# Second expert layer: down products taken from rounded halves, with the splitting given to three engines

## The diff under test

In the second layer alone, both operands of the down product are now split. ScalarE copies the unit's 768 columns of down weights to an f32r high half (`high_d`) and the activation to an f32r high half (`copy_a`, as before but rounded); VectorE subtracts for the activation's low half (`low_a`); GpSimd subtracts for the weights' low half (`low_d`); TensorE takes nine f32r matmuls of 256 columns where it took three f32 ones. The four semaphores of the up weights become two, with counts to match.

```diff
+            if resident:
+                aT = [sb(f"aT{i}", [P, 2, len(cks), P], F32R) for i in range(2)]
+                Wd = [sb(f"Wd{i}", [P, 2, len(cks) * D], F32R) for i in range(2)]
+                d_high, d_low, a_low = (self.sem(pre + n) for n in ("d_high", "d_low", "a_low"))
...
                     def product_D(n, j, s):
-                        ex = expert_of(pe, s)
-                        pe.wait_ge(a_ready, n + 1)
                         if j % 2 == 0 and not first(s, 1):
                             pe.wait_ge(y_read, s)
-                        for c, (c0, cw) in enumerate(cks):
-                            mm = pe.matmul(ps[:, BY, 0:D], aT[j % 2][0:cw, c, :], down(ex, j, c, cw),
-                                           start=j % 2 == 0 and c == 0, stop=j % 2 == 1 and c == len(cks) - 1)
+                        if resident:
+                            pe.wait_ge(a_low, n + 1)
+                            pe.wait_ge(d_low, n + 1)
+                            parts = [(i, w, c) for i, w in ((0, 0), (0, 1), (1, 0)) for c in range(len(cks))]
...
+                        for m, (i, w, c) in enumerate(parts):
+                            cw = cks[c][1]
+                            rhs = Wd[j % 2][0:cw, w, c * D:(c + 1) * D] if resident else down(ex, j, c, cw)
+                            mm = pe.matmul(ps[:, BY, 0:D], aT[j % 2][0:cw, i, c, :], rhs,
...
+                    def high_d(n, j, ex):                          # ScalarE
+                        if not first(n, 2):
+                            act.wait_ge(D_done, n - 1)
+                        act.sem_inc(self.carried, 1)
+                        act.copy(Wd[j % 2][:, 0, :], raw(act, ex, j, DN)).then_inc(d_high, 1)
...
                         if not first(n, 1):
                             copy_a(n - 1, (j + 3) % 4)
+                        if resident:
+                            high_d(n, j, expert_of(act, s))
...
+                    def low_a(n, j):                               # VectorE
+                        e.wait_ge(a_ready, n + 1)
+                        full = len([1 for _, cw in cks if cw == P])
+                        low = e.tensor_tensor(aT[j % 2][:, 1, 0:full, :],
+                                              ps[:, BT + j % 2, 0:full * P].rearrange("p (c t) -> p c t", t=P),
+                                              aT[j % 2][:, 0, 0:full, :].bitcast(F32), ALU.subtract)
+                        if full < len(cks):
...
+                        low.then_inc(a_low, 1)
...
                     def unit(n, j, s):
                         ex = expert_of(e, s + 1, resident and exists(n + 2))
+                        if resident and not first(n, 1):
+                            low_a(n - 1, (j + 3) % 4)
                         gate(n, j)
...
                     def unit(n, j, s):                             # GpSimd
                         if j % 2 == 0 and exists(n + 2):
                             gather(s + 2, j // 2)
+                        if resident:
+                            low_d(n, j, s)
                         if j % 2 == 1 and not first(s, 1):
                             scatter(s - 1, (j // 2 + 1) % 2)
+
+                    def low_d(n, j, s):
+                        ex = expert_of(pool, s)
+                        pool.wait_ge(d_high, n + 1)
+                        pool.sem_inc(self.carried, 1)
+                        pool.tensor_tensor(Wd[j % 2][:, 1, :], raw(pool, ex, j, DN), Wd[j % 2][:, 0, :].bitcast(F32),
+                                           ALU.subtract).then_inc(d_low, 1)
```

More of the change, by code:

```diff
@@ L700, in experts @@
             xT = [sb(f"xT{i}", [P, 2, KC, P], F32R) for i in range(2)]
-            aT = [sb(f"aT{i}", [P, len(cks), P]) for i in range(2)]
+            if resident:
+                aT = [sb(f"aT{i}", [P, 2, len(cks), P], F32R) for i in range(2)]
+                Wd = [sb(f"Wd{i}", [P, 2, len(cks) * D], F32R) for i in range(2)]
+                d_high, d_low, a_low = (self.sem(pre + n) for n in ("d_high", "d_low", "a_low"))
+            else:
+                aT = [sb(f"aT{i}", [P, 1, len(cks), P]) for i in range(2)]
             NX, NY = 2, 1 if resident else 2
@@ L710, in experts @@
             w_in = [self.w1_in] if resident else [self.sem(pre + f"w_in{i}") for i in range(4)]
-            (from_ready, to_ready, x_turned, x_high, x_low, A_high, A_low, G_high, G_low,
+            (from_ready, to_ready, x_turned, x_high, x_low, W_high, W_low,
              A_done, G_done, D_done, sil_ready, act_ready, a_turned, a_ready, y_read) = (
                 self.sem(pre + n) for n in (
-                    "from_ready", "to_ready", "x_turned", "x_high", "x_low", "A_high",
-                    "A_low", "G_high", "G_low", "A_done", "G_done", "D_done", "sil_ready",
+                    "from_ready", "to_ready", "x_turned", "x_high", "x_low", "W_high", "W_low", "A_done", "G_done", "D_done", "sil_ready",
                     "act_ready", "a_turned", "a_ready", "y_read"))
@@ L741, in down @@
             def down(ex, j, c, cw):
[L743 to L746, removed]
+                rows = self.W_down[0:cw, bass.ds(ex * 2 + j % 2, 1), c * D:(c + 1) * D]
                 return rows.rearrange("p a d -> p (a d)")
@@ L771, in fetch @@
                                 if not first(n, 4):
-                                    sp.wait_ge(G_low, n + hf - 3)
+                                    sp.wait_ge(W_low, n * 2 + 2 * hf - 6)
                                 sp.dma_start(W[j + hf] if j + hf < 2 else W[j + hf][:], W_dram[bass.ds(ex * 2 + hf, 1), :, 0:DN.start].rearrange(
@@ L777, in _ @@
                     self.load_media(sp, 0)
-                    sp.wait_ge(G_low, units)
+                    sp.wait_ge(W_low, units * 2)
                     for u in range(NY):
@@ L799, in product_G @@
                     def product_G(n, j):
-                        pe.wait_ge(G_low, n + 1)
+                        pe.wait_ge(W_low, n * 2 + 2)
                         if not first(n, 2):
@@ L805, in product_A @@
                     def product_A(n, j, s):
-                        pe.wait_ge(A_low, n + 1)
+                        pe.wait_ge(W_low, n * 2 + 1)
                         if not first(n, 2):
@@ L813, in product_D @@
                     def product_D(n, j, s):
-                        ex = expert_of(pe, s)
-                        pe.wait_ge(a_ready, n + 1)
                         if j % 2 == 0 and not first(s, 1):
                             pe.wait_ge(y_read, s)
-                        for c, (c0, cw) in enumerate(cks):
-                            mm = pe.matmul(ps[:, BY, 0:D], aT[j % 2][0:cw, c, :], down(ex, j, c, cw),
-                                           start=j % 2 == 0 and c == 0, stop=j % 2 == 1 and c == len(cks) - 1)
+                        if resident:
+                            pe.wait_ge(a_low, n + 1)
+                            pe.wait_ge(d_low, n + 1)
+                            parts = [(i, w, c) for i, w in ((0, 0), (0, 1), (1, 0)) for c in range(len(cks))]
+                        else:
+                            ex = expert_of(pe, s)
+                            pe.wait_ge(a_ready, n + 1)
+                            parts = [(0, 0, c) for c in range(len(cks))]
+                        for m, (i, w, c) in enumerate(parts):
+                            cw = cks[c][1]
+                            rhs = Wd[j % 2][0:cw, w, c * D:(c + 1) * D] if resident else down(ex, j, c, cw)
+                            mm = pe.matmul(ps[:, BY, 0:D], aT[j % 2][0:cw, i, c, :], rhs,
+                                           start=j % 2 == 0 and m == 0, stop=j % 2 == 1 and m == len(parts) - 1)
                         mm.then_inc(D_done, 1)
@@ L871, in copy_a @@
                         full = len([1 for _, cw in cks if cw == P])
-                        copied = act.copy(aT[j % 2][:, 0:full, :],
+                        copied = act.copy(aT[j % 2][:, 0, 0:full, :],
                                           ps[:, BT + j % 2, 0:full * P].rearrange("p (c t) -> p c t", t=P))
@@ L875, in copy_a @@
                             cw = cks[-1][1]
-                            copied = act.copy(aT[j % 2][0:cw, full, :], ps[0:cw, BT + j % 2, full * P:(full + 1) * P])
+                            copied = act.copy(aT[j % 2][0:cw, 0, full, :], ps[0:cw, BT + j % 2, full * P:(full + 1) * P])
                         copied.then_inc(a_ready, 1)
+                    def high_d(n, j, ex):
[3 more added lines that the diff above has]
+                        act.copy(Wd[j % 2][:, 0, :], raw(act, ex, j, DN)).then_inc(d_high, 1)
                     def high_x(s, par):
@@ L903, in unit @@
                             act.wait_ge(A_done, n + 1)
-                            high(n + 2, nxt, ex_next, A, A_high)
+                            high(n + 2, nxt, ex_next, A, W_high)
                             if j % 2 == 0:
@@ L907, in unit @@
                             act.wait_ge(G_done, n + 1)
```

(28 more changed lines are left out.)

## What the kernel has to compute

```python
gate_logits = einsum('bsd,ed->bse', x, Wg)          # top 2 of 8 experts
h1 = einsum('bsd,ehd->bseh', x, W1)                 # D = 256, hidden 682
h2 = einsum('bsd,ehd->bseh', x, W2)
hidden = silu(h1) * h2
expert_out = einsum('bseh,edh->bsed', hidden, W3)   # the down product
x = x + tanh(g_ffn[1]) * einsum('bsed,bse->bsd', expert_out, gating)
```

## Where the time went without the edit

| what | value |
|---|---|
| median of 3 runs (lowest to highest) | 1315.72 us (1313.27 to 1316.36) |
| the profiled execution's own time | 1313.71 us |
| its span | 1311.9 us |
| 1100 to 1150 us, busy: TensorE matmul / VectorE / ScalarE / GpSimd | 50.00 / 35.26 / 33.40 / 21.80 us |
| the same 50 us: granted TensorE clock | 1.00 |
| number of slots in the layer | 39 |

### One profiled run, no edit

How to read it: one execution, slowest core, us unless ns; L and a number is a source line. 1 busy time by engine, 2 the same in 40 slices (tenths; PEclk the granted TensorE clock), 3 DMA queues, 4 the chain that set the end, 5 groups by cost and what they waited for, 6 DMA issues and landing times. The chain is left out here.

```text
span 1311.9 us, 22294 instructions
## 1 busy us (share of the span) xinstructions
PE 1192.2 (91%) x6763; PEld 1029.6 (78%) x6764; DVE 906.0 (69%) x1569; ACT 760.1 (58%) x1434; POOL 508.5 (39%) x450
## 2 busy tenths in 40 slices
PE   6996599999998999999999999999956899999995
PEld 4565488888876788778887888788845899999995
DVE  5775566676645788678867887688746577676763
ACT  3112366666645788468855876577713566676763
POOL 0000222222233657356744574395401344434342
PEclk9995699999999999999999999999977899999998
DMA  8601576666722224222422332144057522222221
GB/s 278 240 0 65 203 253 242 222 238 236 240 90 97 65 65 113 65 65 65 113 65 49 81 97 65 32 92 117 3 189 279 191 36 36 36 36 36 36 36 24
DMA packets 50046, 147.40 MB, mean 112 GB/s; under 512 B 6496, under 2 KB 26720, under 8 KB 41792
## 3 DMA queue, kind: packets, MB, share of 16 engines
q1 hardware_dynamic: 39232, 129.54, 31.6%
q0 software_dynamic: 9792, 16.52, 6.3%
q10 hardware_dynamic: 960, 0.53, 0.1%
HBM read 97.42 MB, written 14.55 MB: 85 GB/s over the span
## 5 line engine op out<-in xcount | busy, mean ns | idle before, releaser
L1630 POOL TENSOR_TENSOR p_Pr<-p_Pr,p_den 128x1024 f32<-128x1024 f32 x128 | 242.7, 1896 | 231.6 <-DVE p_den L1507 231.5
L789 PE MATMUL ps<-e_Ws,e_xT 128*128 128x342 f32 (+1 forms) x1488 | 308.6, 357 | 3.6 <-DVE e_xT L931 3.6
L789 PEld LDWEIGHTS ps<-e_Ws,e_xT 128*128 128x128 f32 x1488 | 249.9, 191 | 24.4 <-issue 4.3
L1406 ACT CAST p_Ph<-ps 128x512 fp32r<-128x512 f32 x256 | 138.4, 591 | 77.2 <-PE ps L1254 76.6
L1515 DVE TENSOR_TENSOR p_Pl<-ps,p_Ph 128x512 fp32r<-128x512 f32 x256 | 164.0, 681 | 24.7 <-ACT p_Ph L1406 24.5
L1502 DVE TENSOR_REDUCE p_nmax<-ps 128x1 f32<-128x1024 f32 x128 | 154.6, 1208 | 12.8 <-PE ps L1245 12.8
L937 DVE TENSOR_TENSOR e_act<-e_act,ps 128x342 f32<-128x342 f32 (+1 forms) x124 | 71.5, 577 | 118.3 <-PE ps L789 112.5
L1396 ACT ACTIVATE p_Pr<-ps,p_nmax 128x1024 f32<-128x1024 f32 x128 | 144.2, 1127 | 15.4 <-DVE p_nmax L1502 14.9
L1245 PE MATMUL ps<-p_K,p_Q 128*128 128x512 f32 x512 | 144.9, 404 | 3.7 <-DMA p_Q<-p_qHL 3.6
L1254 PE MATMUL ps<-const,p_Pr 128*128 128x128 f32 x1024 | 137.3, 277 | 6.9 <-DVE p_Pl L1515 3.8
L926 DVE TENSOR_TENSOR e_Ws<-W_all,e_Ws 128x684 fp32r<-128x684 f32 x156 | 132.2, 868 | 16.2 <-ACT e_Ws L860 16.1
(11 more groups left out here) (218 smaller groups left out, 2003.7 us busy)
## 6 DMA issues: line engine op xcount, KB each, us to landing
Z<-in_We SPq DMA_DIRECT2D x24, 1024.0 KB, 5.7
e_W<-in_We SPq DMA_DIRECT2D x22, 1024.0 KB, 6.1
W_all<-in_We SPq DMA_DIRECT2D x8, 2136.0 KB, 15.8
p_K<-p_kHL SPq DMA_DIRECT2D x60, 256.0 KB, 4.3
p_Q<-p_qHL SPq DMA_DIRECT2D x60, 256.0 KB, 4.2
W_down<-in_We SPq DMA_DIRECT2D x1, 8192.0 KB, 24.4
p_kv<-p_hold SPq DMA_DIRECT2D x6, 512.0 KB, 5.7
X<-in_x SPq DMA_DIRECT2D x1, 2048.0 KB, 12.1
```

Of the source, the lines that this page charges most:

```text
L789: mm = pe.matmul(out, lhs(i, k), rhs(j, k), start=start and m == 0, stop=stop and m == len(parts) - 1)
L1406: act.copy(Ph[(t // 2) % 2][:, 4 * g:4 * g + 4, (t % 2) * P:(t % 2 + 1) * P], ps[:, BTA + g, :].rearrange("p (c q) -> p c q", q=P)).then_i ...
L1630: pool.tensor_tensor(Pr[t % 3][:], Pr[t % 3][:], den[:, t:t + 1].broadcast_to([P, KEYS]), ALU.mult).then_inc(s_norm, 1)
```

## Expected

TensorE bounded the second expert layer before; GpSimd, at about 8.6 us a slot, was to bound it after. That is 1.35 us a slot more over some 37 slots, 50 us, giving 1365 us, range 1340 to 1388 us.

## Timing with the edit

The kernel now needs 5.4% more time.

The changed kernel takes 1386.14 us (1385.15 to 1386.92), against 1314.72 us for the kernel before in the same runs: 1.0538 times as long, with a 95% interval of 1.0522 to 1.0554, or 71.4 us more. Executions at a clearly lower granted clock are left out of every comparison here; there was one, of 1440.13 us at 0.82, of the kernel with only the gather's index copy moved.

A forecast was written before the change was run, and what follows sets the result against it.

The forecast's parts named there:

- The new products save 0.22 us a unit: TensorE's down product, second expert layer: nine f32r matmuls take 1.08 us against 1.30, saving 17 us over 39 slots.
- GpSimd has too little free time, and sets the pace: GpSimd's in-order queue, second layer: about 8.6 us a slot against TensorE's new 6.8 us, so TensorE waits for it.
- Scatter and gather hold GpSimd for 4.8 us a slot, and small waits add 0.15 us: GpSimd's queue, second layer: 4.8 us plus 3.65 us of subtractions make 8.45 us a slot, with small waits about 8.6.
- The loss falls on some 37 slots, 50 us in all, and nowhere else: Second layer, slots behind the first loads of weights: 1.35 us a slot more than before, 50 us.
- ScalarE and VectorE are at work 3.2 us a unit and add no time of their own: Second layer: both stay below GpSimd's 4.3 us a unit, adding no time unless one's wait lands on another.
- Were GpSimd quick enough, the 17 us would come back and the time be 1299 us: Second layer: GpSimd's subtractions overlap other work or waits, under 6.8 us a slot, TensorE stays the bound; chance of faster 0.07.

## Review

### Why the prediction was right, and where its terms were off

The main cause of the 71.4 us is GpSimd's serial time. In the steady part it is held for the whole of each slot: two subtractions of 1.84 us, and 5.4 us for scatter and gather with the copies and waits between them. That is 9.0 us, and the slot took 9.1, where TensorE had set 7.25 before. The other engines wait for it: TensorE's down product waited 34.4 us for the low half of the weights between 1100 and 1300 us. Two runs bound it from both sides. With the subtraction left out and all other added work kept, the kernel took 1317.73 us, like the kernel before. With nothing but the subtraction added to the kernel before, read by nobody, it took 1379.24 us (one execution), 8.88 us a slot.

The Trainium skill, in "GPSIMD Engine Reference", section "Performance versus the Vector engine", says that a GpSimd elementwise operation with two inputs runs at about 2.6 cycles an element, as the two take turns at the read port. The traces here come near: 1837 ns for 768 columns and 1303 for 512 are 2.09 ns a column more, an estimate of 2.5 cycles at the 1.2 GHz that this section counts with.

Point by point:

- **The new products save 0.22 us a unit.** Right. Nine products take 1.08 us where three took 1.30, and TensorE's own work of a slot is 6.80 us, as forecast.
- **GpSimd has too little free time, and sets the pace.** Right, and this is what decided the direction. Its subtraction, taken as 1.82 us between two measured widths, was 1.84.
- **Scatter and gather hold GpSimd for 4.8 us a slot, and small waits add 0.15 us.** This is the term that was mis-sized: they hold it for 5.4 us. The difference is in the main one instruction. The scatter's index copy took 0.18 us where GpSimd had been idle ahead of it, and 0.83 us where it stood right behind a subtraction. The old trace had the warning: the gather's copy, the same operation right behind the scatter, took 0.76 us in it. So 8.6 us a slot was forecast and 9.1 measured.
- **The loss falls on some 37 slots, 50 us in all, and nowhere else.** The slots lost more: 63.1 us from the first scatter to the last, 61 of them in the 33 steady slots, which lost 1.85 us each and not 1.35. Another 8.3 us were lost ahead of the first scatter, 3.2 of them ahead of this layer, where the forecast had nothing and the cause was not shown. The two make the 21 us between the forecast of 1365 us and the result.
- **ScalarE and VectorE are at work 3.2 us a unit and add no time of their own.** ScalarE's share was near that, 3.2 us with GpSimd's subtraction left out; VectorE's was 3.9 us in the changed kernel, with its stops in it. That they add no time is true for this result, as GpSimd hides them, but not true of the change as such. With GpSimd's subtraction gone the slot took 7.2 us and not 6.8.
- **Were GpSimd quick enough, the 17 us would come back and the time be 1299 us.** This way to the other side was wrong. With GpSimd's subtraction left out the ratio to the kernel before was 1.0006; with ScalarE's rounding of the weights left out too, 1.0002. The slots did get shorter, 7.20 and 7.09 us where 7.25 had been, but the profiled executions reached the first scatter 5 to 6 us later, which took the gain back; why they did stays open. And the slots stayed above 6.8 us: in the latter kernel the down product of one unit a slot still starts some 0.3 us late, behind the result and the activation's low half, which VectorE makes one after the other. That was read from the timeline; no run took VectorE's low half away.

VectorE's subtractions were up to 2.84 us long in the changed kernel, where 0.87 is usual. They stopped while one of GpSimd's ran, as here:

```profile
1192.84 1.84 POOL L1050 TENSOR_TENSOR e_Wd<-W_all,e_Wd 128x768 fp32r<-128x768 f32 x1
...
1192.96 2.45 DVE L943 TENSOR_TENSOR e_Ws<-W_all,e_Ws 128x684 fp32r<-128x684 f32 x1
```

VectorE's began 0.12 us behind GpSimd's and ended 0.73 us behind it, at 1195.41 us. The Trainium skill has this in "SBUF — State Buffer", section "Who interferes with whom": a VectorE operation with two SBUF inputs contends with a GpSimd operation that reads SBUF, the shared ports are an exclusive lock, and the order of issue decides who blocks. The traces agree that they block one another, in both directions. Which one stops cannot be told from the starts on record: in the slot before this one VectorE's began 0.10 us ahead of GpSimd's (1183.79 and 1183.89 us), and it was again VectorE's that was long, at 2.69 us. In the changed kernel this cost little, as it was VectorE that stopped, and GpSimd was the pace anyway. It is also the explanation that is left for why attempts to relieve GpSimd failed; no run kept the two engines' subtractions apart to show it. With the index copies put ahead of the subtractions, so that GpSimd's waits passed under them, the kernel took 1424.61 us: one subtraction of GpSimd a slot became 3.2 us long, and VectorE's up to 3.80. A second result tile did not change that (1422.4 us, one execution). The slot took 10.2 us; the stopped subtraction (1.3 us more) and a new wait of 0.77 us for VectorE's result make 2.1 us of it. How much of that wait comes from VectorE's stops and how much from the lower granted clock of TensorE, 0.90 to 0.97 in the stretches looked at, stays open.

### What to carry to other kernels

Before work is moved to an engine that looks idle, add up what holds it in one period of its queue, from the start of one instruction to the start of the next, with its waits on itself; here GpSimd was busy 44% of the time and yet had 2.5 us of 7.25 free. Price an instruction by one that stands in the same place in the queue, behind other work, and not by one that comes after an idle wait. And look at whom the new work shares a port with: GpSimd beside VectorE operations with two SBUF inputs is a pair to place at different moments, though no run here tried that.

### What the runs showed of the hardware

- In the steady part a GpSimd copy of 128 indices took 0.18 us after idle time and 0.73 to 1.40 us right behind another GpSimd instruction; early in the layer one right behind a subtraction took 0.18. Where nothing stood between them, 0.79 to 0.88 us passed from its end to the indirect transfer that needs it. From the start of the scatter's copy to that of the scatter it was 1.03 us before and 1.67 after.
- GpSimd and VectorE stopped each other for whole subtractions: VectorE's 0.87 us became up to 3.80, GpSimd's 1.84 up to 3.21.
- The scatter's issue took 1.60 us on record in the changed kernel and 1.74 in the one before, but 3.02 us (medians) in the kernel without any splitting of the down weights; from its start to that of the next copy 1.06, 1.2 and 2.5 us passed. Why stays open.
